# Projecting the rows of the self-loop layer in the passes ahead of it, in a graph network on one core

### What is the reference?

```python
# layer 3 (attention, 8 heads): x = layernorm(x + softmax-weighted sum of v over the edges into a node, @ Wo.T)
# layer 4 (4 heads of 64), with the edges and one self-loop per node:
xp = (x @ W).reshape(n, H, C)
a_src = jnp.einsum('nhc,hc->nh', xp, att_src)
a_dst = jnp.einsum('nhc,hc->nh', xp, att_dst)
alpha = jax.nn.leaky_relu(a_src[src] + a_dst[dst], negative_slope=0.2)
amax = jax.ops.segment_max(alpha, dst, num_segments=n)
ex = jnp.exp(alpha - amax[dst])
denom = jax.ops.segment_sum(ex, dst, num_segments=n)
w = ex / denom[dst]
agg = jax.ops.segment_sum(xp[src] * w[..., None], dst, num_segments=n)
out = jax.nn.elu(agg.reshape(n, H * C) + bias)
x = layernorm(x + out)
```

### What does the change do?

A table XP takes the place of the x3 table: 264 columns a row, the projected 256 with the bias and the 8 score terms. The node pass and the second attention pass scatter rows of it. The second attention pass also does the projection of its rows, keeps the x3 row and the XP row side by side in a stretch of device memory for the last pass, and keeps the 8 score terms in SBUF. The first self-loop pass gathers only the XP rows of the sources, and spreads the score terms of the destinations over their edges by scans. The second self-loop pass multiplies the gathered rows in place and has no bias add. One new DMA clears the tail of the table early on.

```diff
     base = env["base"]
+    s_clear = ph.sem("cleared")
+    beyond = env["XP"].rearrange("n f -> (n f)")[N * F:N * FA].rearrange("(p k f) -> p k f", p=P, f=128)
 
     with nc.Block() as block:
+        @block.sync
+        def _(sp):
+            sp.dma_start(beyond, env["zcol"][0:P, :].unsqueeze(1).broadcast_to([P, N * 8 // (P * 128), 128])).then_inc(s_clear, 16)
+            sp.wait_ge(s_clear, 16)
+
         @block.vector
...
-    t1, ex, el, v, out = (ph.sb(n, [P, RING, F]) for n in ("t1", "ex", "el", "v", "out"))
+    xa = ph.sb("xa", [P, RING, FA])
+    ex, el, v, out = (ph.sb(n, [P, RING, F]) for n in ("ex", "el", "v", "out"))
...
-            def put_x(at):
-                s, l = at.slot(RING), at.slot(LONG)
+            def put_x2(at):
+                s = at.slot(RING)
                 pool.wait_ge(s_x2, at.count(1, 1))
                 dram.scatter(env["X2"], meta["write"][:, at.col], x2[:, s, :], s_w2[s])
-                pool.wait_ge(s_x3, at.count(1, 1))
-                dram.scatter(env["X3"], meta["write"][:, at.col], x3[:, l, :], s_w3[s])
+
+            def put_xp(at):
+                s = at.slot(RING)
+                pool.wait_ge(s_xa, at.count(1, 1))
+                dram.scatter(env["XP"], meta["write"][:, at.col], xa[:, s, :], s_w3[s])
 
             def put_out(at):
                 s = at.slot(RING)
                 pool.wait_ge(s_out, at.count(1, 1))
                 dram.scatter(d["out"], meta["write"][:, at.col], out[:, s, :], s_wo[s])
-            run_unrolled(pool, [(14, put_out), (8, put_x), (0, fetch)], T + 1)
+            run_unrolled(pool, [(14, put_out), (8, put_x2), (11, put_xp), (0, fetch)], T + 1)
...
             def product(at):
                 s, b = at.slot(RING), at.slot(2)
                 pe.wait_ge(s_x3T, at.count(1, 1))
-                wait(pe, s_t1, at.count(1, -1))
-                for k in range(KH):
-                    mm = pe.matmul(xp[:, b, 0:F], x3T[:, s, k, :], w_self[:, k, 0:F], start=(k == 0), stop=(k == 1))
-                mm.then_inc(s_xp, 1)
+                wait(pe, s_xa, at.count(1, -1))
+                pe.matmul(xp[:, b, 0:FA], x3T[:, s, 0, :], w_self[:, 0, 0:FA], start=True, stop=False)
+                pe.matmul(xp[:, b, 0:F], env["one3"][:, 0:P], env["bias3"][:, :], start=False, stop=False, skip_group_check=True)
+                pe.matmul(xp[:, b, 0:FA], x3T[:, s, 1, :], w_self[:, 1, 0:FA], start=False, stop=True).then_inc(s_xp, 1)
...
-            def biased(at):
+            def keep_xp(at):
                 s, b = at.slot(RING), at.slot(2)
                 dve.wait_ge(s_xp, at.count(1, 1))
                 wait(dve, s_el, at.count(1, 1 - RING))
-                dve.tensor_tensor(t1[:, s, :], xp[:, b, 0:F], env["bias_all"][0:P, :], ALU.add).then_inc(s_t1, 1)
+                wait(dve, s_w3[s], at.uses(RING, 16))
+                dve.tensor_copy(xa[:, s, :], xp[:, b, 0:FA]).then_inc(s_xa, 1)
...
             return
         dve, s, H = self.dve, at.slot(RING), self.heads
         a = self.weights[:, at.col, :].rearrange("p o h -> p (o h)")
+        if self.msg is None:
+            rows = self.V[:, at.col, 0:F].rearrange("p o (h c) -> p (o h) c", h=H)
+            dve.tensor_tensor(rows, rows, a.unsqueeze(2).broadcast_to([P, H, F // H]), ALU.mult).then_inc(self.sem_msg, 1)
+            return
         wait(dve, self.summed, at.count(1, 1 - RING))
         dve.tensor_copy(self.msg[:, s, F:F + H], a).then_inc(self.sem_msg, 1)
         dve.tensor_tensor(self.msg[:, s, 0:F].rearrange("p (h c) -> p h c", h=H),
@@ -1771,11 +1787,13 @@
             dve.wait_ge(self.sem_carry, 1)
             dve.tensor_tensor(self.acc[:, s, :], self.carried, self.lead[:, :], ALU.add).then_inc(self.summed, 1)
             return
-        dve.wait_ge(self.sem_msg, at.count(2, 2))
+        in_place = self.msg is None
+        dve.wait_ge(self.sem_msg, at.count(1, 1) if in_place else at.count(2, 2))
         wait(dve, self.summed, at.count(1))
         wait(dve, self.sem_lead, at.count(1, 1 - RING))
+        rows = self.V[:, at.col, 0:F + self.heads].rearrange("p o f -> p (o f)") if in_place else self.msg[:, s, :]
         dve.scalar_tensor_tensor(out=self.acc[:, s, :], in0=self.acc[:, (s - 1) % RING, :], scalar=self.meta["same"][:, at.col],
-                                 in1=self.msg[:, s, :], op0=ALU.mult, op1=ALU.add).then_inc(self.summed, 1)
+                                 in1=rows, op0=ALU.mult, op1=ALU.add).then_inc(self.summed, 1)
 
...
-    u, x3 = ph.sb("u", [P, RING, F]), ph.sb("x3", [P, RING, F])
+    u, x3, x3T = ph.sb("u", [P, RING, F]), ph.sb("x3_xp", [P, RING, F + FA]), ph.sb("x3T", [128, RING, KH, P])
     st, mv, neg, q, lnq, r, nm = (ph.sb(n, [P, RING, k]) for n, k in (("st", 6), ("mv", 2), ("neg", 1), ("q", 1), ("lnq", 1), ("r", 1), ("nm", 1)))
     tp, op, cps = ph.ps("tp", [128, 2, 4, 128]), ph.ps("op", [P, 2, 512]), ph.ps("cps", [P, 512])
-    s_l, s_w = [ph.sem(f"kept_rows{k}") for k in range(LONG)], [ph.sem(f"stored{k}") for k in range(RING)]
+    tp3, xp = ph.ps("tp3", [128, 4, 128]), ph.ps("xp", [P, 2, 512])
...
+
+            def keep(at):
+                s = at.slot(RING)
+                sp.wait_ge(s_xa, at.count(1, 1))
+                for a, n in CUTS:
+                    sp.dma_start(env["D3"][at.col, a:a + n, :].rearrange("o p f -> (o p) f"), x3[a:a + n, s, :]).then_inc(s_k[s], 16)
+            run_stages(sp, [(8, keep), (0, load)], T + 1, unroll=LONG, behind=LONG)
+            for s in range(RING):
+                sp.wait_ge(s_k[s], 32 * (T // RING + (s == 0)))
 
...
             def put(at):
                 s = at.slot(RING)
-                pool.wait_ge(s_x3, at.count(1, 1))
-                dram.scatter(env["X3"], meta["write"][:, at.col], x3[:, s, :], s_w[s])
+                pool.wait_ge(s_xa, at.count(1, 1))
+                dram.scatter(env["XP"], meta["write"][:, at.col], x3[:, s, F:F + FA], s_w[s])
...
+            def turn_x3(at):
+                s = at.slot(RING)
+                pe.wait_ge(s_x3, at.count(1, 1))
+                wait(pe, s_x3T, at.count(1))
+                for k in range(KH):
+                    mm = pe.transpose(tp3[:, k, 0:P], x3[:, s, 128 * k:128 * k + 128], env["ident"][0:P, 0:P])
+                mm.then_inc(s_t3, 1)
+
+            def product_x3(at):
+                s, b = at.slot(RING), at.slot(2)
+                pe.wait_ge(s_x3T, at.count(1, 1))
+                wait(pe, s_xa, at.count(1, -1))
+                wait(pe, s_ends, at.count(1, -1))
+                pe.matmul(xp[:, b, 0:FA], x3T[:, s, 0, :], w_self[:, 0, 0:FA], start=True, stop=False)
+                pe.matmul(xp[:, b, 0:F], env["one3"][:, 0:P], env["bias3"][:, :], start=False, stop=False, skip_group_check=True)
+                pe.matmul(xp[:, b, 0:FA], x3T[:, s, 1, :], w_self[:, 1, 0:FA], start=False, stop=True).then_inc(s_xp, 1)
+
             def carry_over(at):
                 if at.is_lead:
                     sums.carry_over(pe, carry)
-            run_stages(pe, [(0, carry_over), (2, product), (1, turn)], T + 1)
+            run_stages(pe, [(0, carry_over), (6, product_x3), (5, turn_x3), (2, product), (1, turn)], T + 1, unroll=LONG, behind=LONG)
...
             def norm(at):
-                normalise(act, ca, at, s_q, q, lnq, r, neg, nm, u, x3, s_w, s_x3)
-            run_stages(act, [(4, norm), (0, copy)], T + 1)
+                s = at.slot(RING)
+                wait(act, s_k[s], at.uses(RING, 32))
+                normalise(act, ca, at, s_q, q, lnq, r, neg, nm, u, x3[:, :, 0:F], s_w, s_x3)
+
+            def copy_x3(at):
+                s = at.slot(RING)
+                act.wait_ge(s_t3, at.count(1, 1))
+                wait(act, s_xp, at.count(1, 1 - RING))
+                act.copy(x3T[:, s, :, :], tp3[:, 0:KH, 0:P]).then_inc(s_x3T, 1)
+
+            def keep_xp(at):
+                s, b = at.slot(RING), at.slot(2)
+                act.wait_ge(s_xp, at.count(1, 1))
+                act.copy(x3[:, s, F:F + FA], xp[:, b, 0:FA]).then_inc(s_xa, 1)
+                act.copy(ends[:, at.col, :].rearrange("p o h -> p (o h)"), xp[:, b, F:FA]).then_inc(s_ends, 1)
+            run_stages(act, [(6, keep_xp), (5, copy_x3), (4, norm), (0, copy)], T + 1, unroll=LONG, behind=LONG)
...
-def self_scores(nc, env, V, edge, loop):
+        attention_sums(nc, env, V, score, most, ends)
+
+
+
+def self_scores(nc, env, V, ends, edge, loop, top):
 
     ph = Phase(nc, "self1")
-    meta, w = env["meta"][1], env["w_self"]
-    xd, xs = ph.sb("xd", [P, RING, F]), ph.sb("xs", [P, RING, F])
-    xT = ph.sb("xT", [128, RING, 4, P])
-    a_s, hd, sc = ph.sb("a_s", [P, RING, H1]), ph.sb("hd", [P, RING, F + 8]), ph.sb("sc", [P, RING, 2, H1])
-    tp, sp_, dp = ph.ps("tp", [128, 2, 4, 128]), ph.ps("src", [P, 2, 512]), ph.ps("dst", [P, 2, 512])
-    s_d, s_s, s_o, s_o2 = ([ph.sem(f"{n}{k}") for k in range(RING)] for n in ("dst_rows", "src_rows", "kept", "kept_h"))
```

(115 more changed lines are left out.)

63 lines of the change are left out of this document (15 added, 48 removed).

### What did one profiled run look like?

How to read it: one execution, slowest core, us unless ns; L and a number is a source line. 1 busy time by engine, 2 the same in 40 slices (tenths; PEclk the granted TensorE clock), 3 DMA queues, 4 the chain that set the end, 5 groups by cost and what they waited for, 6 DMA issues and landing times. The chain is left out here.

```text
span 5053.8 us, 93726 instructions
## 1 busy us (share of the span) xinstructions
PE 3329.1 (66%) x16903; PEld 2581.7 (51%) x16903; DVE 3669.6 (73%) x12819; ACT 2722.4 (54%) x6433; POOL 3223.5 (64%) x3127
## 2 busy tenths in 40 slices
PE   4999644459999887777776666666696776760000
PEld 2899622238888755555554555554686444540000
DVE  7788633345555599999998877777456993229998
ACT  0777422226666588788885666666342554433333
POOL 0466588854343367777776788888774346756777
PEclk9999855569999999999998776666898778995555
DMA  0788533324444488888886233333453334652222
GB/s 26 209 238 237 155 79 79 79 78 162 162 162 162 147 267 261 261 262 261 261 261 196 73 77 78 78 78 77 110 128 82 85 89 121 170 136 81 76 76 63
DMA packets 443985, 718.00 MB, mean 142 GB/s; under 512 B 177627, under 2 KB 288278, under 8 KB 443836
## 3 DMA queue, kind: packets, MB, share of 16 engines
q1 hardware_dynamic: 257212, 542.65, 35.4%
q0 software_dynamic: 186624, 173.97, 14.5%
HBM read 350.75 MB, written 373.17 MB: 143 GB/s over the span
## 5 line engine op out<-in xcount | busy, mean ns | idle before, releaser
L1201 PE MATMUL nodes_xp<-w_self,nodes_x3T 128*125 128x256 f32 x1600 | 449.0, 403 | 231.4 <-DVE nodes_elu L1307 231.4
L1073 POOL TENSOR_TENSOR mlp_r_parts<-mlp_r,mlp_r_parts 128x500 fp32r<-128x500 f32 x200 | 253.5, 1268 | 402.2 <-ACT mlp_r_parts L1059 392.8
L1337 POOL TENSOR_SCALAR nodes_x<-nodes_u,nodes_r,nodes_nm 125x256 f32<-125x256 f32 x800 | 447.1, 571 | 79.1 <-DVE nodes_nm L1300 79.1
L1201 PEld LDWEIGHTS nodes_xp<-w_self,nodes_x3T 128*125 128x125 f32 x1600 | 268.9, 188 | 311.4 <-issue 195.5
L1345 POOL TENSOR_TENSOR nodes_v<-nodes_elu,nodes_x 125x512 f32<-125x512 f32 x200 | 253.5, 1267 | 223.2 <-DVE nodes_elu L1307 222.0
L767 PE MATMUL gram<-gin_both,gin_am 125*128 125x257 f32 x404 | 206.3, 666 | 267.6 <-DVE gin_both L750 267.6
L1792 PE MATMUL self_cps<-self_acc,carry 125*125 125x260 f32 x2 | 1.2, 719 | 488.6 <-DVE self_acc L1777 488.6
L1098 DVE BATCH_NORM_STATS2 mlp_stats<-mlp_y 128x500 f32 (+1 forms) x200 | 136.3, 682 | 254.0 <-ACT mlp_y L1049 254.0
L177 POOL DMA_INDIRECT by_src<-rank_recs,rank_place x100 | 119.6, 1196 | 290.9 <-DVE rank_recs L496 290.3
L767 PEld LDWEIGHTS gram<-gin_both,gin_am 125*128 125x128 f32 x404 | 118.2, 322 | 355.7 <-issue 336.8
L1012 PE MATMUL mlp_y<-mlp_hT,mlp_w 128*128 128x500 f32 x1200 | 296.9, 396 | 1.8 <-DVE mlp_hT L1092 1.0
(11 more groups left out here) (384 smaller groups left out, 12567.1 us busy)
## 6 DMA issues: line engine op xcount, KB each, us to landing
X<-nodes_x SPq DMA_DIRECT2D x200, 448.0 KB
Y<-mlp_y SPq DMA_DIRECT2D x100, 500.0 KB
nodes_y<-Y SPq DMA_DIRECT2D x100, 500.0 KB
rank_xin<-x SPq DMA_DIRECT2D x100, 448.0 KB
H<-rank_xc SPq DMA_DIRECT2D x100, 448.0 KB
mlp_h<-H SPq DMA_DIRECT2D x100, 448.0 KB
nodes_x<-x SPq DMA_DIRECT2D x100, 448.0 KB
out<-nodes_out SPq DMA_DIRECT2D x100, 448.0 KB
```

Source lines behind the costliest of these rows:

```text
L1073: pool.tensor_tensor(rp[:, s, 1, m, :], r[:, s, m, :], rp[:, s, 0, m, :], ALU.subtract).then_inc(s_rp, 1)
L1201: pe.matmul(xp[:, b, j, :], x3T[:, s, k, P * j:P * j + P], w_self[:, k, 0:F], start=(k == 0), stop=False)
L1337: pool.tensor_scalar(dst[:, s, j, :], u[:, s, j, :], r[:, s, k, j:j + 1], nm[:, s, k, j:j + 1], ALU.mult, ALU.add).then_inc(done, 1)
```

### How fast was the old version?

| what | value |
|---|---|
| time, median of 3 runs | 5054.67 us (5049.72 to 5056.97) |
| the profiled execution | 5055.55 us, its span 5053.8 us |
| busy share of the span | PE 66%, DVE 73%, ACT 54%, GpSimd 64% |
| node pass (gat), 2763 to 3557 us | GpSimd 504 instructions, 635.4 us busy; PE 491.6, DVE 592.0 us |
| second attention pass, 3905 to 4205 us | DVE 275.6 us busy, ACT 160.4, PE 207.1 |
| first self-loop pass, 4212 to 4527 us | GpSimd 242.1 us busy, PE 241.1, DVE 65.9 |
| second self-loop pass, 4557 to 5045 us | DVE 481.9 us busy, GpSimd 372.4, ACT 179.3 |
| running sum for the lead, mean of one on DVE | 477 ns in the attention pass, 1043 ns in the second self-loop pass |

### Faster or slower?

New time over old: 0.9695, so faster.

The changed kernel takes 4899.17 us, the median of 4 runs (4896.07 to 4900.73), against 5052.49 us for the kernel before on the same chip. The ratio is 0.9695, 95% interval 0.9678 to 0.9712, so the change saves about 153 us. The profiled execution has a span of 4898.6 us.

The account below looks back on a forecast made before the run. GpSimd's gathers bound the first self-loop pass, stretched VectorE the second, a ScalarE-TensorE ring the attention pass. Terms -160 - 75 + 220 = -15 us gave 5040 us, range 4955 to 5130 us.

Parts of the forecast that it names:

- The node pass: Node pass: unmoved, set by GpSimd's five indirect DMAs per tile before and after; VectorE's bias add becomes a 264-column copy.
- The first self-loop pass: First self-loop pass: GpSimd's 200 gathers set it, half go, about 101 issues of 1.51 us remain; 160 us less.
- The second self-loop pass: Second self-loop pass: VectorE, stretched by three GpSimd steps, loses 0.75 us of 4.8 us per tile; 75 us less.
- the attention pass: Second attention pass: added transposes, product and copies raise a tile from 2.97 to 5.1 us, plus 8 us drain; 220 us more.
- faster: Whole kernel: terms sum to -15 us, 5040 us; chance of faster 0.51, within 0.2% 0.08, slower 0.41.
- the term for the add: Second self-loop pass: dropping the bias add (1112 ns, waiting included) and the weight copy saves 0.75 us per tile together.
- The long lead sum: Second self-loop pass: VectorE's running sum takes 1043 ns against 480 in the attention pass, stretched by GpSimd's adds and products.
- a ring: Attention pass: step order makes ScalarE and TensorE wait on each other, 4.2 us a tile at full clock, 6.2 at half.
- the clock: Attention pass: TensorE's clock stays mixed as before (0.70), 5.1 us a tile; mostly half clock would give 5130 us.
- a steady full clock: Attention pass: the case in the faster direction, TensorE steadily at full clock, giving 4950 us for the kernel.
- The way around the ring: Attention pass: ScalarE's norm (1.40 us) releases new transposes; TensorE's old product and transposes follow, then ScalarE's onT and three new copies.

### Why the forecast had the direction right and the size wrong

**The measured outcome.** The kernel went from 5052.49 to 4899.17 us. Three passes carry it: the first self-loop pass became 153.6 us shorter, the second 140.8 us shorter, and the attention pass that took the projection over 135.0 us longer. The forecast was 5040 us (4955 to 5130), and the time fell below the range. Two terms were mis-sized, both to the same side: the attention pass was given 85 us too many, and the second self-loop pass 66 us too few of gain. The direction was right by little: the forecast gave "faster" a chance of 0.51 and 15 us.

**The first self-loop pass, right.** The forecast said that GpSimd's gathers set the pace, at 1.51 us each, and that half of them go, for 160 us. The measured 153.6 us agree; two pauses of about 4 us each between the gathers that are left, of a cause unknown, are about what is short of 160. With only the second gather per tile restored, and no projection or store, the pass took 145 us more, so the gathers were the main cause of this term.

**The second self-loop pass, mechanism right and size off.** The forecast said that GpSimd's three steps a tile stretch VectorE's operations, and gave the removed bias add and the dropped weight copy together 0.75 us a tile, 75 us. Measured were 141 us, 1.37 us a tile. With an add of zeros in the add's place the pass took 116 us more, which is 1.15 us a tile; with the message buffer and weight copy back alone it took 12 us more. The two sum to 128 of 141 us, and the 13 left were not traced. The step that failed is the term for the add, and the add is the main cause of the gain in this pass. The add was 0.88 us long but cost 1.15 us. A GpSimd step stretches VectorE operations beside it, and it also moves the GpSimd steps behind it in GpSimd's list to other places in VectorE's round. With the add, in three rounds of four, the addition that makes v began beside VectorE's denominators, which then took 0.73 us for four elements, and the step after it beside the totals, which took 0.81 us instead of 0.38. Without it, it began beside the running sum, already under way, and the statistics; neither was stretched, and the lead sum behind them took 0.61 us instead of 0.48. That these new places make up the difference is read from the timelines; no kernel moved the steps alone. The Trainium skill, SBUF — State Buffer, section "Who interferes with whom", has the rule for which pairs meet: a VectorE instruction with two SBUF inputs against a GpSimd one that reads SBUF, with issue order deciding which waits. The trace agrees on the pairs here, since the one-input statistics took 413 to 418 ns in every kernel while the two-input lead sum went from 1043 to 613 ns. On the order the trace agrees only in part: in 20 of 83 rounds of the kernel with the zero add, the lead sum started 0.14 us ahead of the GpSimd step and was still the one held up, to 1.18 us.

The long lead sum, on which the forecast of this term was built, was not for the most part a matter of GpSimd's adds and products. In the kernel before, it took 1.00 us beside the issue of a scatter in 62 of the 83 rounds between 4600 and 5000 us, starting 0.36 us after the issue and ending 0.13 us after it, and 1.18 us beside the v step in the other 21:

```profile
4650.59 1.22 POOL L177 DMA_INDIRECT out<-self_out,write  x1 [0.19 <-issue]
4650.95 1.00 DVE L1786 SCALAR_TENSOR_TENSOR self_lead<-self_acc,lead_end,self_lead 125x260 f32<-125x260 f32 x1
```

So the stretch of this operation follows where GpSimd's issue falls as well. No kernel moved the issue alone.

Two other readings of this gain fell. A GpSimd step with one input tile instead of two cost 92 us, where a third of the two-input step's 116 us had been the most that this reading allowed. A step on ScalarE, a copy of 0.39 us in the same place between the quotients and the exponential, cost nothing (360.3 us against 360.5). So neither the number of tiles read by GpSimd nor the longer way to the exponential was the main cause.

**The attention pass, a ring as forecast, its clock and its course wrong.** The forecast said that the order of steps makes a ring through ScalarE and TensorE, of 4.2 us a tile at full clock and 6.2 at half clock, and took 5.1 us as a mix. Measured was 4.0 us a tile with a granted clock of 0.97 over the pass, and of 1.00 from 3960 us on. The step that failed is the clock, which was taken to stay mixed as before (0.70). At a steady full clock the forecast's own figure was 4950 us, which lies below its range; nearly all of the 51 us that were still missing is the second self-loop pass. That there is a ring was right: with the same work in another order, a tile took 2.96 us, the pass 102 us less and the kernel 4805.64 us, 94 us less than the changed one.

The way around the ring was drawn wrongly. The forecast had the transposes of x3 waiting for the norm, but that wait was 0.2 us in 300. What closed the ring was TensorE waiting for the copy x3T before the projection (86.5 us in 300), and ScalarE waiting behind TensorE's list (129.5 us in 300): TensorE's list of 2.9 us, the new projection included, then four copies on ScalarE, 1.0 us. That the size came out close was luck in part. The norm (1.3 us after the copy x3T) and the projection (1.7 us) are about equally long; the terms named in the forecast add up to 4.36 us and not 4.2; and the 2.97 us that it set against them, 300 us over 101 tiles, holds the start and the end of the pass too, while a tile took 2.74 us.

**The node pass, right.** It was said not to move, because GpSimd's five indirect DMAs a tile set it before and after. Its window went from 794 to 798 us, and everything ahead of the attention pass together took 4.3 us more, which is less than the 9.6 us by which kernels with the same front part differ, though all of them are later than the kernel before. That the DMAs set its pace was not tried.

### What carries over to other kernels?

Gathers that are taken out of a pass set by GpSimd's issues gained nearly the full price of each issue here (145 of the 154 us, at 1.51 us each); where work is added to a pass with several engines in fixed orders, follow one round through all the lists first, because an order that lets two engines wait for each other cost 1.04 us a tile here, while with the better order the added work cost 0.22 us a tile against the kernel before (2.96 against 2.74 us, the latter at a lower clock). When VectorE is busy all the time, compare the mean of one operation with the same operation in another pass; if it is longer, look for what GpSimd does beside it, its DMA issues included, and cost a GpSimd step by the VectorE operations that all GpSimd steps will then meet, not by its own length. A forecast that hangs on TensorE's clock should give the time at either level and not a mixture taken over from the kernel before.

### What was not expected of the hardware?

The granted clock did not follow the busy share of the pass. Before, TensorE was busy 207 of 300 us and was granted 0.70, going between the two levels of 1.2 and 2.4 GHz: 0.50 at 4107 to 4119 us with a tile in 3.0 us, and 0.92 at 4122 to 4134 us. After, it was busy 300.6 of 428 us, the same share, and was granted 0.97. With the ring opened it was 1.00. What makes the difference between the first two was not tried.

A VectorE operation with four elements can take as long as a GpSimd step with 256: the denominators had a median of 566 ns after and 737 ns before, where the shortest of them took 155 and 143 ns.

The issue of a scatter seems to hold VectorE up as well, and not only GpSimd's compute steps. The lead sum of the kernel before, in 62 of 83 rounds, was told above. In the kernel with the one-input step the denominators end 0.06 to 0.08 us after a scatter issue in all 79 rounds between 4600 and 4940 us, with no compute step of GpSimd ending there. But the lead sum beside the same issue takes its usual 0.47 us, so where in the issue an operation falls seems to matter. No kernel tried such an issue alone:

```profile
4751.65 1.28 POOL L178 DMA_INDIRECT out<-self_out,write  x1 [0.20 <-issue]
...
4751.93 0.47 DVE L1804 SCALAR_TENSOR_TENSOR self_lead<-self_acc,lead_end,self_lead 125x260 f32<-125x260 f32 x1
...
4752.32 0.68 DVE L2266 SCALAR_TENSOR_TENSOR self_den<-self_acc,self_loop 125x4 f32<-125x4 f32 x1
```

The Trainium skill, SBUF — State Buffer, section "Who interferes with whom", names a wait the other way round, of GpSimd's making of DMA descriptors for VectorE. In this pass of the changed kernel the scatter issues are longer than in its attention pass (median 1333 against 1189 ns); that this is the cause was not tried.
